# Halving the tanh on GpSimd before VectorE sums it

## The chip, the cores and the metric

The kernel runs on one core of a Trainium2 chip. The metric is the time of one execution in microseconds (us) on the device, as the median of several runs. Beside it stands a trace of one profiled execution, with every instruction of the engines: TensorE (PE, matmuls; PEld, its weight loads), VectorE (DVE), ScalarE (ACT), GpSimd (POOL) and SyncE (SP, which here only issues DMAs).

## The reference

Two blocks follow each other on `x` of 4 x 512 x 128. Each is attention times the silu of a mixture of eight experts, added to `x`. The change touches only the first block's attention, and of it the fitness of each row:

```python
attn = jnp.einsum('bhtd,bhsd->bhts', q, k) / np.sqrt(HD)      # 16 heads of 8
mask = ((j <= i) & (j >= i - WIN)).astype(attn.dtype)         # WIN = 64
masked_attn = attn * mask
gene_means = jnp.mean(jax.nn.sigmoid(masked_attn), axis=-1)
denom = gene_means + 0.5
sum_inv = jnp.sum(1.0 / denom, axis=2, keepdims=True)
gene_fitness = 1.0 / (denom * sum_inv)
weighted = masked_attn * gene_fitness[..., None]
logits = weighted + (1.0 - mask) * -10000000000.0
attn_w = jax.nn.softmax(logits, axis=-1)
```

The sigmoid is computed as a tanh of half the score. For each row and head the kernel needs the sum of the tanh over the 128 keys that the window can reach, and the maximum of the scores over the same keys.

## The kernel before

All engines follow hand-written lists. The outer loop runs over ten periods, the inner one over eleven steps `k` of a period; within a step every engine's list has a fixed order, written out as a row of `if`s. In period p, layer 0 does the first pass over batch `b0 = p - 1` (scores, tanh, maximum, sum) in steps 0 to 7, and the second pass (logits, exp, weighing with the values) over the batch before in steps 3 to 10. Layer 1 does the same from period 5 on. In between run the experts' groups of two tiles of 128 tokens, at fixed steps of the table `GROUP_AT` (for layer 0 from period 1, step 4 to period 3, step 4).

A piece of the first pass is 64 x 2 rows by 8 heads by 128 keys, a tile of 128 x 1024 in PSUM. TensorE makes the scores (`scores0`), ScalarE writes their tanh to SBUF (`tanh`), and VectorE reduces both (`reduce0`): the maximum from PSUM, which frees the bank for TensorE, and the sum from SBUF. There are 8 pieces a batch and 32 in all. The tanh tile `th`, a part of `pT`, has two buffers: the tanh of piece i waits for the sum of piece i - 2:

```python
ac.wait_ge(f.sc1, i + 1)
if i >= 2:
    ac.wait_ge(f.sum, i - 1)
```

After step 7 `inverse` turns the sums into 1/denom, and its result goes through TensorE, which adds over the rows, back to VectorE and ScalarE for the second pass.

GpSimd has few computations. It scatters the normalised rows, sorted by expert, to HBM (`scatter`, 16 DMAs, then the scaling of three weights of layer 1), loads the experts' weights two steps after a group's start (`load_weights`, behind a wait for that group's output `y`), gathers the experts' rows back four at a time (`gather`), and adds the residual (`residual`, behind a wait for VectorE's normalised rows). For batch 0 the join of both parts stands at step 2 of period 4, and the gather for the next batch comes right behind it on GpSimd's list. The first gather stands at step 6 of period 3.

In period 1 the next batch's projection shares the PSUM bank `M` with the first batch's values: `square_sums` (TensorE), `mean_square` (VectorE, step 3, line 1160), which frees the bank, `values0` (TensorE, step 3, line 559), and only then, at step 4, `pe_turn` of the first group (line 368), copied by ScalarE at line 399. `split` (lines 304 to 310) cuts q and k into three bf16 parts in steps 5 and 6.

Of the kernel before, what the change touches and what calls it, by code (L numbers as in the profile page):

```python
# [8 lines left out]
ALU = mybir.AluOpType  # L9
# [3 lines left out]
P = 128  # L13
D = 128
B, T = 4, 512
# [3 lines left out]
NU = T // 64  # L19
# [79 lines left out]
def block_kernel(nc, a, out, dbg):  # L99
    with ExitStack() as ctx:  # L100
# [329 lines left out]
        class First:  # L430
# [11 lines left out]
            kld0 = sem("a0_first_k_packed")  # L442
            sc1, th, sum, mx = sem("a0_scores"), sem("a0_tanh"), sem("a0_tanh_summed"), sem("a0_max")
            inv, tot, sinv = sem("a0_inverse"), sem("a0_inverse_summed"), sem("a0_inverse_total_read")
            fit, fT, fTs = sem("a0_fitness"), sem("a0_fitness_turned"), sem("a0_fitness_kept")
# [583 lines left out]
        def vector_program(dv):  # L1029
# [150 lines left out]
            def reduce0(b, n):  # L1180
                t, hf = n // 2, n % 2
                dv.wait_ge(f.th, NU * b + n + 1)
                nc.vector.tensor_reduce(gmx[b % 2][:, t, :].rearrange("p (a r) -> p a r", a=2)[:, :, 4 * hf:4 * hf + 4],  # L1183
                                        SLOT[PLACE["p1", 0, b, n]].rearrange("p (a j k) -> p a j k", a=2, k=P),
                                        AX.X, ALU.max).then_inc(f.mx, 1)
                nc.vector.tensor_reduce(tsum[:, t, :].rearrange("p (a r) -> p a r", a=2)[:, :, 4 * hf:4 * hf + 4],  # L1186
                                        th[:, n % 2, :].rearrange("p (a j k) -> p a j k", a=2, k=P),
                                        AX.X, ALU.add).then_inc(f.sum, 1)
# [188 lines left out]
            for p in PERIODS:  # L1377
                b0, b1, c = p - 1, p - 5, p - 7
                for k in range(STEPS):
# [49 lines left out]
                    if 0 <= b0 < B and k < NU:  # L1429
                        reduce0(b0, k)  # L1430
                    if 0 <= b1 < B and k < NU:
                        reduce1(b1, k)
# [27 lines left out]
        def gpsimd_program(po):  # L1460
# [8 lines left out]
            def scatter(L):  # L1469
                po.wait_ge(n_xn, NTT * (L + 1))  # L1470
                po.wait_ge(r_pos, L + 1)
                for t in range(NTT):
                    po.indirect_dma_start(out=sorted_x, out_offset=bass.IndirectOffsetOnAxis(ap=pos[:, t:t + 1], axis=0),  # L1473
                                          in_=xn[:, t * D:(t + 1) * D], in_offset=None).then_inc(r_sorted, 16)

            def gather(L, c):
# [58 lines left out]
            for p in PERIODS:  # L1535
                c = p - 7
                for k in range(STEPS):
# [4 lines left out]
                    if s - 2 in GROUP and GROUP[s - 2] % NG + 2 < NG:  # L1542
                        po.wait_ge(ex.y, GROUP[s - 2] + 1)
                        ex.load_weights(po, GROUP[s - 2] + 2)
                    if s - 2 == GROUP_AT[NG - 1]:
                        gather(0, 0)
# [267 lines left out]
```

## Time and profile before

| | |
|---|---|
| median of 3 runs | 577.97 us (577.71 to 587.45) |
| the profiled execution | 579.9 us, its span 578.2 us |
| TensorE busy | 425.0 us (74%) |
| VectorE busy | 380.5 us (66%) |
| ScalarE busy | 210.4 us (36%) |
| GpSimd busy | 125.9 us (22%) |
| sum of the tanh, line 1186 | 32 x 1.209 us = 38.7 us |
| maximum, line 1183 | 32 x 1.220 us = 39.0 us |

The span runs from the first to the last instruction of the trace; the execution's own time adds what lies around it. Busy shares are means over the whole span, over stages with different limits, so they tell little about which engine holds the others up. For that the timelines of single engines are read: a row there has a start, a duration, the instruction and, in brackets, how long the engine had been idle and what ended that.

### The profile page before, as it was taken

Reading aid. Unit: us, or ns where it says so; the run is one execution under the profiler, and the core shown is the slowest. Engines: PE = TensorE matmul, PEld = TensorE weight load, DVE = VectorE, ACT = ScalarE, POOL = GpSimd, SP = SyncE. Lnnn points to the kernel's source line nnn. Section 1 sums busy time; section 2 is a strip of 40 time slices with the busy share of each in tenths; the row PEclk is TensorE's granted clock in tenths of the full one; section 3 lists DMA queues with packets and bytes.
Section 4 is the critical chain, followed back from the end, with each engine's and each line's share of the span. In section 5 each row is a group of like instructions: output and inputs, shape, how many; then the busy total and the mean of one; then the engine's idle time right before and its main releaser. Section 6 shows DMA issues by size and latency. Waiting matters only on the chain.

```text
span 578.2 us, 15002 instructions
## 1 busy us (share of the span) xinstructions
PE 425.0 (74%) x6314; PEld 308.1 (53%) x6318; DVE 380.5 (66%) x914; ACT 210.4 (36%) x247; POOL 125.9 (22%) x150
## 2 busy tenths in 40 slices
PE   3765556878787848675859769748997888978816
PEld 1643446666565624433435356436787657875614
DVE  6657484488686687988885868736646644454346
ACT  2304420386546732460252332116510461108313
POOL 6237200100010020131513120731000300001470
PEclk9657695899799866685785766559888988879758
DMA  8665146856664042031530400644334533320112
GB/s 259 236 173 177 36 132 179 201 161 150 163 166 140 11 108 61 24 87 43 126 100 27 109 12 3 224 126 141 103 101 122 193 106 101 99 66 14 29 45 74
DMA packets 48935, 64.04 MB, mean 111 GB/s; under 512 B 9330, under 2 KB 40434, under 8 KB 48610
## 3 DMA queue, kind: packets, MB, share of 16 engines
q1 hardware_dynamic: 40660, 34.10, 21.9%
q0 software_dynamic: 8208, 28.99, 16.4%
q8 instruction: 50, 0.82, 0.6%
q14 instruction: 17, 0.14, 0.1%
HBM read 39.08 MB, written 8.06 MB: 82 GB/s over the span
## 4 chain that ended last, share of the span: by engine, by line
PE 45%; DVE 27%; issue 9%; POOL 9%; ACT 8%; DMA 2%; SPq 0%; DVEq 0%; ACTq 0%; POOLq 0%
PE ps_turn L390 9%; PE ps_turn L378 5%; POOL sorted_x L1473 5%; DVE tsum L1186 3%; DVE gm L1183 3%; PE ps_proj L806 3%; POOL moe L1481 3%; PE ps_score L734 2%; PE ps_score L795 2%; PE ps_proj L777 2%; PE ps_score L760 2%; PE ps_proj L664 2%; ACT pT L929 2%; DVE turned L1236 2%; DVE left L307 2%
## 5 line engine op out<-in xcount | busy, mean ns | idle before, releaser
L938 ACT ACTIVATE pT<-ps_score 128x1024 f32<-128x1024 f32 x64 | 65.3, 1024 | 135.5 <-PE ps_score L760 74.7
L390 PE MATMUL ps_turn<-wblock,xn 128*128 128x128 f32 x368 | 58.0, 323 | 11.4 <-ACT xn L404 10.7
L355 POOL DMA_DIRECT2D wblock<-in_L_we x38 | 20.5, 541 | 209.7 <-issue 209.7
L390 PEld LDWEIGHTS ps_turn<-wblock,xn 128*128 128x128 f32 x368 | 55.2, 237 | 13.6 <-ACT xn L404 12.5
L929 ACT ACTIVATE pT<-ps_score 128x1024 f32<-128x1024 f32 x32 | 32.7, 1023 | 64.7 <-PE ps_score L608 63.5
L378 PE MATMUL ps_turn<-xgT,wblock 128*128 128x128 f32 x368 | 50.9, 294 | 7.1 <-issue 5.6
L1183 DVE TENSOR_REDUCE gm<-ps_score 128x8 f32<-128x1024 f32 x32 | 39.0, 1220 | 25.0 <-ACT pT L929 24.8
L1287 DVE TENSOR_REDUCE gm<-ps_score 128x16 f32<-128x1024 f32 x32 | 38.9, 1215 | 22.0 <-PE ps_score L734 21.9
L378 PEld LDWEIGHTS ps_turn<-xgT,wblock 128*128 128x128 f32 x368 | 47.6, 207 | 9.8 <-issue 7.5
L1481 POOL DMA_INDIRECT moe<-sorted_y,pos x32 | 30.8, 964 | 53.8 <-DMA sorted_y<-ys 28.5
L425 DVE TENSOR_TENSOR ys<-ps_turn,wblock 128x256 f32<-128x256 f32 (+1 forms) x24 | 9.9, 412 | 47.1 <-PE ps_turn L390 47.1
L1473 POOL DMA_INDIRECT sorted_x<-xn,pos x32 | 31.4, 981 | 37.4 <-DVE pos L1119 28.3
L1186 DVE TENSOR_REDUCE tsum<-pT 128x8 f32<-128x1024 f32 x32 | 38.7, 1209 | 0.0
L1236 DVE STREAM_TRANSPOSE turned<-ps_proj 128x512 f32<-128x512 f32 x32 | 22.7, 708 | 13.6 <-PE ps_proj L777 11.4
L664 PE MATMUL ps_proj<-pT,v 128*32 128x256 f32 x256 | 27.3, 506 | 5.7 <-DVE turned L1236 5.0
L417 DVE TENSOR_SCALAR xn<-ps_turn,wblock 128x128 f32<-128x128 f32 x92 | 24.8, 342 | 5.5 <-PE ps_turn L378 5.5
L777 PE MATMUL ps_proj<-pT,v 128*18 128x64 f32 x1024 | 24.7, 247 | 1.1 <-ACT pT L938 1.0
L399 ACT ACTIVATE xgT<-ps_turn 128x256 f32<-128x256 f32 (+1 forms) x24 | 8.9, 370 | 43.7 <-PE ps_turn L368 43.7
L368 PE MATMUL ps_turn<-first,xg 128*128 128x128 f32 x46 | 11.8, 344 | 17.6 <-DMA xg<-sorted_x 15.9
L777 PEld LDWEIGHTS ps_proj<-pT,v 128*18 128x18 f32 x1024 | 18.4, 111 | 9.4 <-issue 5.3
L1466 POOL TENSOR_TENSOR rstd<-var,neghalf 128x8 f32<-128x8 f32 x4 | 6.7, 1677 | 71.1 <-DVE var L1048 71.1
L795 PE MATMUL ps_score<-sqk,third 128*128 128x512 f32 x32 | 18.3, 706 | 4.3 <-ACT pT L938 2.9
(270 smaller groups left out, 870.4 us busy)
## 6 DMA issues: line engine op xcount, KB each, us to landing
wblock<-in_L_we POOLq DMA_DIRECT2D x38, 578.0 KB, 5.2
wblock<-in_L_we SPq DMA_DIRECT2D x8, 578.0 KB, 4.5
qT<-xs SPq DMA_DIRECT2D x24, 128.0 KB, 2.6
q2raw<-xn SPq DMA_DIRECT2D x24, 128.0 KB
xg<-sorted_x SPq DMA_DIRECT2D x22, 128.0 KB, 2.5
sorted_y<-ys SPq DMA_DIRECT2D x22, 128.0 KB, 1.8
eq<-xs SPq DMA_DIRECT2D x18, 128.0 KB, 2.5
ek<-xl SPq DMA_DIRECT2D x18, 128.0 KB, 2.7
```

What stands on the lines that cost most here:

```text
L378: ins = te.matmul(bank[:, c * P:(c + 1) * P], w1[:, 2 * (g % 2) + n, c * P:(c + 1) * P], xgT[:, n, :], start=True, stop=True)
L390: ins = te.matmul(EX[:, n * P:(n + 1) * P], hT[:, n, c * P:(c + 1) * P], w2[:, 2 * (g % 2) + n, c * D:(c + 1) * D], start=(c == 0), stop=( ...
L664: ins = te.matmul(o, v0[b % 2][:, u, 32 * g:32 * g + 32], pT[:, n % 2, par * 512 + hf * 256:par * 512 + hf * 256 + 256], start=True, stop= ...
L777: ins = te.matmul(o, v[:, b % 2, m, 18 * h:18 * h + 18], pT[:, n % 2, 64 * h:64 * h + 64], start=True, stop=True)
L929: nc.scalar.activation(th[:, n % 2, :], SLOT[PLACE["p1", 0, b, n]], ACT.Tanh, scale=0.5).then_inc(f.th, 1)
L938: nc.scalar.activation(pT[:, n % 2, :], SLOT[PLACE["p2", L, b, u]], ACT.Exp).then_inc(s.p, 1)
L1183: nc.vector.tensor_reduce(gmx[b % 2][:, t, :].rearrange("p (a r) -> p a r", a=2)[:, :, 4 * hf:4 * hf + 4], SLOT[PLACE["p1", 0, b, n]].rear ...
L1186: nc.vector.tensor_reduce(tsum[:, t, :].rearrange("p (a r) -> p a r", a=2)[:, :, 4 * hf:4 * hf + 4], th[:, n % 2, :].rearrange("p (a j k) ...
L1236: nc.vector.transpose(turned[:, :], CT).then_inc(s.tb, 1)
L1287: nc.vector.tensor_reduce(gm[:, b % 2, :].rearrange("p (a m r) -> p a m r", a=2, m=NU)[:, :, m, :], SLOT[PLACE["p1", 1, b, m]].rearrange(" ...
L1473: po.indirect_dma_start(out=sorted_x, out_offset=bass.IndirectOffsetOnAxis(ap=pos[:, t:t + 1], axis=0), in_=xn[:, t * D:(t + 1) * D], in_o ...
L1481: po.indirect_dma_start(out=moe[:, t * D:(t + 1) * D], out_offset=None, in_=sorted_y, in_offset=bass.IndirectOffsetOnAxis(ap=pos[:, t:t + ...
```

## The change

A new function on GpSimd, `halve_tanh`, waits for the tanh of a piece and adds, for every row and head, the second 64 columns of the tanh to the first 64, in place. VectorE's sum then reads only the first 64 columns of each head. The sum has a function of its own, `sum_tanh`, which waits for GpSimd's new semaphore `half`. It is called one piece late: behind the maximum of piece k stands the sum of piece k - 1, and behind the last maximum of a period stand the last two sums.

```diff
--- before.py
+++ after.py
@@ -441,6 +441,7 @@
             qld, kld, q2ld = sem("a0_q_packed"), sem("a0_k_packed"), sem("a0_fit_q_packed")
             kld0 = sem("a0_first_k_packed")
             sc1, th, sum, mx = sem("a0_scores"), sem("a0_tanh"), sem("a0_tanh_summed"), sem("a0_max")
+            half = sem("a0_tanh_halved")
             inv, tot, sinv = sem("a0_inverse"), sem("a0_inverse_summed"), sem("a0_inverse_total_read")
             fit, fT, fTs = sem("a0_fitness"), sem("a0_fitness_turned"), sem("a0_fitness_kept")
             spread, q2 = sem("a0_fitness_spread"), sem("a0_fit_q")
@@ -1183,8 +1184,12 @@
                 nc.vector.tensor_reduce(gmx[b % 2][:, t, :].rearrange("p (a r) -> p a r", a=2)[:, :, 4 * hf:4 * hf + 4],
                                         SLOT[PLACE["p1", 0, b, n]].rearrange("p (a j k) -> p a j k", a=2, k=P),
                                         AX.X, ALU.max).then_inc(f.mx, 1)
+
+            def sum_tanh(b, n):
+                t, hf = n // 2, n % 2
+                dv.wait_ge(f.half, NU * b + n + 1)
                 nc.vector.tensor_reduce(tsum[:, t, :].rearrange("p (a r) -> p a r", a=2)[:, :, 4 * hf:4 * hf + 4],
-                                        th[:, n % 2, :].rearrange("p (a j k) -> p a j k", a=2, k=P),
+                                        th[:, n % 2, :].rearrange("p (a j k) -> p a j k", a=2, k=P)[:, :, :, 0:P // 2],
                                         AX.X, ALU.add).then_inc(f.sum, 1)
 
             def keep_values0(b):
@@ -1428,6 +1433,10 @@
                         join_windows(b1 - 2, 3)
                     if 0 <= b0 < B and k < NU:
                         reduce0(b0, k)
+                        if k >= 1:
+                            sum_tanh(b0, k - 1)
+                        if k == NU - 1:
+                            sum_tanh(b0, k)
                     if 0 <= b1 < B and k < NU:
                         reduce1(b1, k)
                     if 0 <= b0 < B and k == 7:
@@ -1472,6 +1481,11 @@
                 for t in range(NTT):
                     po.indirect_dma_start(out=sorted_x, out_offset=bass.IndirectOffsetOnAxis(ap=pos[:, t:t + 1], axis=0),
                                           in_=xn[:, t * D:(t + 1) * D], in_offset=None).then_inc(r_sorted, 16)
+
+            def halve_tanh(b, n):
+                po.wait_ge(f.th, NU * b + n + 1)
+                t4 = th[:, n % 2, :].rearrange("p (c z k) -> p c z k", c=8, z=2)
+                nc.gpsimd.tensor_tensor(t4[:, :, 0, :], t4[:, :, 0, :], t4[:, :, 1, :], ALU.add).then_inc(f.half, 1)
 
             def gather(L, c):
                 if c == 0:
@@ -1542,6 +1556,8 @@
                     if s - 2 in GROUP and GROUP[s - 2] % NG + 2 < NG:
                         po.wait_ge(ex.y, GROUP[s - 2] + 1)
                         ex.load_weights(po, GROUP[s - 2] + 2)
+                    if 0 <= p - 1 < B and k < NU:
+                        halve_tanh(p - 1, k)
                     if s - 2 == GROUP_AT[NG - 1]:
                         gather(0, 0)
                     if s in JOIN:
```

GpSimd's list at the start of period 1. `sorted_x<-xn,pos` are the scatters, `third` are the weights that are scaled, `wblock` the expert weights. Before:

```order
L1473 DMA sorted_x<-xn,pos 2944x128 x16
L1534 TENSOR_SCALAR third<-third 128x256
L1534 TENSOR_SCALAR third<-third 128x128
L1534 TENSOR_SCALAR third<-third 128x512
L354 TENSOR_LOAD expert
L354 ISA x2
L355 ISA
L355 DMA wblock<-in_L_we 128x1156
```

and after:

```order
L1482 DMA sorted_x<-xn,pos 2944x128 x16
L1548 TENSOR_SCALAR third<-third 128x256
L1548 TENSOR_SCALAR third<-third 128x128
L1548 TENSOR_SCALAR third<-third 128x512
L1488 TENSOR_TENSOR pT<-pT 128x8x64 x6
L354 TENSOR_LOAD expert
L354 ISA x2
L355 ISA
L355 DMA wblock<-in_L_we 128x1156
```

The adds of pieces 0 to 5 now stand between the scaling and the first load of expert weights.

VectorE's list at the same place (`bout`, `fold` belong to the bias of layer 1; `gm` is the maximum, `tsum` the sum, `rmsn` the mean square of the next batch). Before:

```order
L1273 TENSOR_TENSOR bout<-ps_proj,third 128x128
L1275 COPY fold<-fold 128x1
L1183 TENSOR_REDUCE gm<-ps_score 128x2x4
L1186 TENSOR_REDUCE tsum<-pT 128x2x4
L1183 TENSOR_REDUCE gm<-ps_score 128x2x4
L1186 TENSOR_REDUCE tsum<-pT 128x2x4
L1183 TENSOR_REDUCE gm<-ps_score 128x2x4
L1186 TENSOR_REDUCE tsum<-pT 128x2x4
L1160 TENSOR_SCALAR rmsn<-ps_proj 128x128
L1183 TENSOR_REDUCE gm<-ps_score 128x2x4
L1186 TENSOR_REDUCE tsum<-pT 128x2x4
```

and after:

```order
L1278 TENSOR_TENSOR bout<-ps_proj,third 128x128
L1280 COPY fold<-fold 128x1
L1184 TENSOR_REDUCE gm<-ps_score 128x2x4 x2
L1191 TENSOR_REDUCE tsum<-pT 128x2x4
L1184 TENSOR_REDUCE gm<-ps_score 128x2x4
L1191 TENSOR_REDUCE tsum<-pT 128x2x4
L1161 TENSOR_SCALAR rmsn<-ps_proj 128x128
L1184 TENSOR_REDUCE gm<-ps_score 128x2x4
L1191 TENSOR_REDUCE tsum<-pT 128x2x4
```

The sum of piece 0 has moved behind the maximum of piece 1, ahead of the maximum of piece 2, and so on; the mean square now stands behind the sum of piece 1 instead of that of piece 2.

GpSimd's list around the first two gathers (`moe<-sorted_y`), at the end of period 3 and in period 4 (`rstd` and `s_out` are the join's root and residual). Before:

```order
L355 DMA wblock<-in_L_we 128x1156
L1481 DMA moe<-sorted_y,pos 128x128 x4
L1466 TENSOR_TENSOR rstd<-var,neghalf 128x8
L1490 TENSOR_TENSOR s_out<-xn,bout 128x512
L1481 DMA moe<-sorted_y,pos 128x128 x4
L1466 TENSOR_TENSOR rstd<-var,neghalf 128x8
```

and after:

```order
L355 DMA wblock<-in_L_we 128x1156
L1488 TENSOR_TENSOR pT<-pT 128x8x64 x5
L1495 DMA moe<-sorted_y,pos 128x128 x4
L1488 TENSOR_TENSOR pT<-pT 128x8x64 x4
L1475 TENSOR_TENSOR rstd<-var,neghalf 128x8
L1504 TENSOR_TENSOR s_out<-xn,bout 128x512
L1495 DMA moe<-sorted_y,pos 128x128 x4
L1488 TENSOR_TENSOR pT<-pT 128x8x64 x5
```

The add of piece 7 of period 3 stands behind the first gather, with those of pieces 0 to 2 of period 4 after it; the adds of pieces 3 to 7 of period 4 stand behind the join's root, residual and gather. On VectorE's list the half sum of piece 3 there follows the maximum of piece 4, and the maximum of piece 5 comes next.

## Rows read from the trace of the kernel before

**Rows 1.** Busy time of the engines, and the chain that ended last, by line

```profile
PE 425.0 (74%) x6314; PEld 308.1 (53%) x6318; DVE 380.5 (66%) x914; ACT 210.4 (36%) x247; POOL 125.9 (22%) x150
...
by line: issue 9.4%; PE ps_turn L390 9.1%; PE ps_turn L378 5.4%; POOL sorted_x L1473 5.1%; DVE tsum L1186 3.4%; DVE gm L1183 3.1%; PE ps_proj L806 3.0%; POOL moe L1481 2.6%; PE ps_score L734 2.4%; PE ps_score L795 2.3%; PE ps_proj L777 2.1%
```

**Rows 2.** The page's groups of tanh, maximum and sum: busy us, mean ns, idle before

```profile
L929 ACT ACTIVATE pT<-ps_score 128x1024 f32<-128x1024 f32 x32 | 32.7, 1023 | 64.7 <-PE ps_score L608 63.5
...
L1183 DVE TENSOR_REDUCE gm<-ps_score 128x8 f32<-128x1024 f32 x32 | 39.0, 1220 | 25.0 <-ACT pT L929 24.8
...
L1186 DVE TENSOR_REDUCE tsum<-pT 128x8 f32<-128x1024 f32 x32 | 38.7, 1209 | 0.0
```

**Rows 3.** Single lines: count, duration ns min/median/max, first and last start

```profile
L1490 POOL TENSOR_TENSOR s_out<-xn,bout x4: 1260/1266/1272, 245.0 to 339.4; 128x512 f32<-128x512 f32 x4
...
L1512 POOL TENSOR_TENSOR s_out<-s_out,third x4: 1267/1272/1647, 393.4 to 562.8; 128x512 f32<-128x512 f32 x4
...
L1112 DVE TENSOR_REDUCE tiles<-left x2: 286/286/286, 35.7 to 357.8; 128x8 f32<-128x128 f32 x2
```

**Rows 4.** GpSimd's timeline from 38 us: start, duration, line

```profile
38.60 1.07 POOL L1473 DMA_INDIRECT sorted_x<-xn,pos  x1 [8.32 <-DVE pos L1119]
...
58.69 3.06 POOL L1534 TENSOR_SCALAR third<-third 128x256 f32<-128x256 f32 x3
```

**Rows 5.** The other engines' timelines, 50 to 66 us

```profile
50.49 0.28 DVE L1160 TENSOR_SCALAR rmsn<-ps_proj 128x128 f32<-128x128 f32 x1
...
51.19 3.20 PE L559 MATMUL ps_proj<-second,xnT 128*128 128x32 f32 x14
62.19 0.69 PE L368 MATMUL ps_turn<-first,xg 128*128 128x128 f32 x2 [7.81 <-DMA xg<-sorted_x]
...
62.91 0.38 ACT L399 ACTIVATE xgT<-ps_turn 128x256 f32<-128x256 f32 x1 [11.43 <-PE ps_turn L368]
...
65.66 1.23 DVE L1183 TENSOR_REDUCE gm<-ps_score 128x8 f32<-128x1024 f32 x1 [10.11 <-ACT pT L929]
```

**Rows 6.** VectorE's and GpSimd's timelines at the end of period 2

```profile
146.25 0.41 DVE L425 TENSOR_TENSOR ys<-ps_turn,wblock 128x256 f32<-128x256 f32 x1
...
149.05 0.53 POOL L355 DMA_DIRECT2D wblock<-in_L_we  x1 [0.63 <-issue]
...
149.35 0.23 DVE L1203 TENSOR_TENSOR inv<-tsum,second 128x64 f32<-128x64 f32 x1
```

**Rows 7.** The same at the end of period 3

```profile
208.32 0.28 DVE L425 TENSOR_TENSOR ys<-ps_turn,wblock 128x128 f32<-128x128 f32 x1
...
214.52 0.23 DVE L1203 TENSOR_TENSOR inv<-tsum,second 128x64 f32<-128x64 f32 x1
...
214.84 0.96 POOL L1481 DMA_INDIRECT moe<-sorted_y,pos  x1 [0.30 <-issue]
```

**Rows 8.** The same in period 4

```profile
245.05 1.27 POOL L1490 TENSOR_TENSOR s_out<-xn,bout 128x512 f32<-128x512 f32 x1 [2.91 <-DVE xn L1064]
...
250.32 0.95 POOL L1481 DMA_INDIRECT moe<-sorted_y,pos  x1 [0.30 <-issue]
...
246.45 1.21 DVE L1186 TENSOR_REDUCE tsum<-pT 128x8 f32<-128x1024 f32 x1
249.15 1.22 DVE L1183 TENSOR_REDUCE gm<-ps_score 128x8 f32<-128x1024 f32 x1 [1.49 <-ACT pT L929]
```

**Rows 9.** The two engines' timelines near the program's end

```profile
562.83 1.65 POOL L1512 TENSOR_TENSOR s_out<-s_out,third 128x512 f32<-128x512 f32 x1 [1.23 <-DVE sqq L1346]
...
562.67 0.68 DVE L1138 SCALAR_TENSOR_TENSOR moe<-xrT,moe 128x512 f32<-128x512 f32 x1
563.39 1.64 DVE L1139 TENSOR_TENSOR s_out<-moe,s_out 128x512 f32<-128x512 f32 x1
```

**Rows 10.** ScalarE and VectorE at 70 us

```profile
69.13 1.03 ACT L929 ACTIVATE pT<-ps_score 128x1024 f32<-128x1024 f32 x1 [3.50 <-PE ps_score L608]
...
70.36 0.69 DVE L307 TENSOR_TENSOR left<-xsT,xs 128x512 f32<-128x512 f32 x1
```

## The prediction

> **What bounds the kernel now.** I read the chain that ended last first, then the groups of instructions behind its entries, then the timelines of VectorE, ScalarE, GpSimd and TensorE over layer 0's attention (about 43 to 262 us), which alone is touched. The chain gives 3.4% of 578.2 us, 19.7 us, to the sum of the tanh on VectorE [rows 1]; its entries last about 1.16 us each, so 17 of the 32 sums [rows 2] lie on it. The reader should see in it that no engine is the bound for long: the chain goes VectorE, ScalarE, TensorE and back, since each engine works down a list in fixed order. What lies on one list ahead of an instruction that another engine waits for is therefore as important as the instruction's length.
>
> **What VectorE saves.** A sum over 128x1024 takes 1.209 us [rows 2], a reduction over 128x128 takes 0.286 us [rows 3]. The straight line between them is 1.03 ns a column, and gives 0.68 us for 512 columns: 0.53 us saved, 16.9 us of busy time for 32. On the chain it is at most 17 x 0.53 = 9.0 us. I count 13 of the 17. Two belong to the last piece of periods 2 and 3, where a wait named below takes over; the last piece of period 4 runs two half sums back to back, 1.36 for 1.21 us; and one in period 1, at 79 us, has a wait of 4.8 us for weights behind it. **13 x 0.53 = -6.9 us.** The row cannot show whether runs of 64 columns with a gap cost more; the bounds for a sum are 0.29 and 1.21 us.
>
> **What GpSimd adds.** Each piece gets an add of 128x512, in place, both operands in SBUF. The nearest rows are its two adds of the same size at 1.27 us [rows 3]; with a gap 1.3 us. 32 are 41 us on an engine that is busy for 125.9 of 578.2 us [rows 1], so its load is no concern. Its list is. The add waits its turn there behind work that before had nobody but DMAs waiting for it; the half sum waits for the add on VectorE's list; and behind the half sum stand VectorE's next steps, and the tanh two pieces on, which overwrites the same buffer. In most steps the half sum comes one step after its add, some 5 us, which covers the 1.3 us and also a load of weights. Four places are not covered.
>
> **Place 1, the start.** GpSimd issues 16 scatters from 38.60 us and then scales three weights until 58.69 + 3.06 = 61.75 [rows 4]. Attention's first pieces run meanwhile: before, VectorE passed piece 1 and its next step, the mean square, at 50.49, and TensorE did the values by 54.39 [rows 5]. In the new order VectorE stands at the half sum of piece 0. Add 61.8 to 63.1; half sum to 63.8; tanh of piece 2, which waited for it, 1.02 us [rows 2], to 64.9; maximum 1.22 us to 66.1; half sum of piece 1 to 66.8; mean square 0.28 us to 67.1. TensorE's values stand behind that, as they use the bank that it frees: from the mean square's end to theirs was 54.39 - 50.77 = 3.6 us, so 70.7. On TensorE's list only then comes the transpose of the experts' first rows, which ran at 62.19 when the rows arrived; ScalarE's copy of it at 62.91 and the rest of the chain follow [rows 5]. **+8.5 us.** Before, this engine time was free, as all waited for the scatter.
>
> **Place 2, piece 7 of period 2.** Here a load of two weights stands ahead of the add. It waits for the expert output at 146.25 and its second issue ends at 149.58 [rows 6]. Add to 150.9, half sum to 151.6; the inverse of the sums started at 149.35. **+2.3 us.** Piece 7 has no step between its add and its half sum, only a maximum and a half sum.
>
> **Place 3, piece 7 of period 3.** The first four gathers end at 214.84 + 0.96 = 215.80 [rows 7]; they cannot move up, as they wait for the last expert output at 208.32 to be stored. Add to 217.2, half sum to 217.9, against an inverse at 214.52. **+3.4 us.**
>
> **Place 4, piece 3 of period 4.** The residual starts at 245.05, when VectorE has normalised batch 0, and the next four gathers end at 251.27 [rows 8]. Add to 252.7, half sum to 253.4. The tanh of piece 5 needs this buffer: 1.02 us more, and the maximum of piece 5 comes at 254.45 instead of 249.15, where VectorE had slept 1.49 us already. **+5.3 us.**
>
> **Both engines at SBUF.** Where GpSimd's add runs beside a VectorE operation with two SBUF operands, the trace shows that they exclude each other: VectorE's multiply of 128x512, 0.69 us alone (the subtraction in [rows 10]), took 1.64 us beside the add at 562.83, which itself took 1.65 after VectorE's earlier operation [rows 9]. So an add that starts inside VectorE's splitting of q and k may hold it for 1.64 - 0.69 = 0.95 us. The tanh of piece 5 ends at 70.2, just ahead of such a subtraction at 70.36 [rows 10]; I find seven such meetings over the four periods (piece 5 of period 1, pieces 4 and 6 of period 2, pieces 5 and 6 of periods 3 and 4). Bounds 0 and 7 x 0.95 = 6.6 us; I take the middle, 3.0, as the meetings depend on tenths of a microsecond and all times shift.
> The Trainium skill (SBUF — State Buffer, SBUF: two separate sides) says that GpSimd and a VectorE instruction with two SBUF inputs take a shared port pair as an exclusive lock for a whole instruction; by that rule, the trace agrees, at 1.64 against 0.69 us, and every meeting would cost its full share, which is rival (a) below.
>
> **The sum.** 8.5 + 2.3 + 3.4 + 5.3 = 19.5; less 6.9; plus 3.0: +15.6 us. The new expert output ahead of place 2 comes some 0.5 us sooner, which takes off as much: **+15 us**. The chain's later parts, layer 1 and its experts, wait for layer 0's end and keep their length. The profiled execution took 579.9 us for a span of 578.2, 1.9 above the median; I add to the median: 577.97 + 15 = **593.0 us**.
>
> **The rivals.** (a) Every meeting at SBUF costs its full share: +12.6 + 6.6, less 0.5, is +18.7, 596.7 us. For: the one row at 563 us; against: an add that comes second waits itself and costs nobody. (b) The start is half absorbed. During the wait TensorE stands idle, but ahead of the transpose only the values are left, and behind it other steps could run sooner, as pieces 0 to 3 are then fully done; if half of 8.5 is won back, 593.0 - 4.2, or with no meetings either, about 586 us. Against: the lists of TensorE and VectorE have a fixed order. (c) Not slower, the other side: VectorE's list is the bound and the adds are hidden. Its place is the 17 sums on the chain; its price -9.0 us, 569.0 us, within 2%. For: these sums are on the chain, and GpSimd is idle three quarters of the time. It decides for no change or better once the four places together cost under 9 us, that is, when VectorE reaches the half sums later than I read. Against: the scatter's rows leave no room at place 1. (d) The change doesn't do what it says: runs of 64 columns take as long as 128, nothing is saved, and the time is 593 + 6.9 = 600 us. (e) All 32 sums count, -16.9, 561 us.
>
> **How the numbers follow.** Forecast 0.50, (a) 0.17, (b) 0.18, (c) 0.10, (d) 0.03, (e) 0.02. 2%, 11.6 us, is about what a measurement of this kernel can tell from no change, so slower begins at 589.5. The forecast, (a) and (d) lie above it, and a little of (b) does: slower 0.71. (c) and most of (b) are within: 0.27. Faster 0.02. The range reaches over the forecast, (a) and the better part of (b): 584 to 600.
>
> **What the profile would show.** Place 1: GpSimd's first add after 61 us, and a wait of VectorE for it of 15 us or more; the transpose of the first expert rows at about 70.7 instead of 62.19. Places 2 to 4: waits of VectorE for GpSimd of about 1 to 2, 2 to 4 and 6 us, just after the last load, the gathers and the gathers again. The half sum at 0.68 us, the add at 1.27. Operations of 0.69 us with two SBUF operands (the splits) with a mean above that would show the meetings, a mean of 0.69 their absence. The prediction is wrong if the transpose stands near 62 us, or if layer 0's attention ends less than 10 us later than at 262.

## The result, and the profile after

The changed kernel takes **598.12 us** (median of 10 runs, 594.29 to 600.31), the kernel before 580.0 us beside it (10 runs, 576.76 to 587.45). The ratio is 1.0314, with an interval from 1.0273 to 1.0354: 18.1 us slower. The forecast was 593.0 us, 15 us slower. Of the 5.1 us between forecast and result, 2.0 are the kernel before, whose median had stood at 577.97 us over three runs, and 3.1 are the change. A ratio here leaves out runs more than 1.5% above the fastest of their kernel.

The page of the changed kernel, its busy time and two of its groups, which answer to [rows 1] and [rows 2]:

```profile
PE 424.5 (71%) x6314; PEld 304.4 (51%) x6318; DVE 369.4 (62%) x914; ACT 210.5 (35%) x247; POOL 167.0 (28%) x182
...
L1488 POOL TENSOR_TENSOR pT<-pT 128x512 f32<-128x512 f32 x32 | 40.9, 1283 | 61.1 <-ACT pT L930 60.9
...
L1191 DVE TENSOR_REDUCE tsum<-pT 128x8 f32<-128x512 f32 x32 | 21.6, 678 | 28.2 <-POOL pT L1488 28.2
```

VectorE's sums fell from 38.7 to 21.6 us, the 17 us that the change was to save, and the kernel lost as much. The last column tells where: before, the sum never waited; now it waits 28.2 us for GpSimd. VectorE's whole busy time fell by 11.1 us only, so 6 us went to something else on that engine.

The waits of layer 0's attention, 36 to 290 us (us in total, times, longest):

```profile
DVE tsum L1191 <- POOL pT L1488: 28.2, 6, 15.8
ACT pT L930 <- DVE tsum L1191: 25.5, 4, 16.3
DVE gm L1184 <- ACT pT L930: 24.7, 20, 2.1
```

and of the kernel before:

```profile
DVE gm L1183 <- ACT pT L929: 24.8, 14, 10.1
```

Six waits of the sum, one of them 15.8 us, and behind it the tanh, which waits for the sum to give its buffer back. The third row has the same total as before, but 20 waits instead of 14: the tanh now comes late for the maximum more often, and a little each time.

**Place 1.** The timeline of the changed kernel around the first add, GpSimd, VectorE and TensorE in turn (start, duration, line, idle before). The first scatter starts at 36.85 us here and at 38.60 before [rows 4], so 1.75 us go on top of each time of this kernel when it is set against one of before.

```profile
36.85 1.07 POOL L1482 DMA_INDIRECT sorted_x<-xn,pos  x1 [8.32 <-DVE pos L1120]
...
56.95 3.06 POOL L1548 TENSOR_SCALAR third<-third 128x256 f32<-128x256 f32 x3
59.99 2.47 POOL L1488 TENSOR_TENSOR pT<-pT 128x512 f32<-128x512 f32 x2
...
61.27 0.69 DVE L1191 TENSOR_REDUCE tsum<-pT 128x8 f32<-128x512 f32 x1 [15.75 <-POOL pT L1488]
...
64.84 0.28 DVE L1161 TENSOR_SCALAR rmsn<-ps_proj 128x128 f32<-128x128 f32 x1
...
65.54 3.20 PE L560 MATMUL ps_proj<-second,xnT 128*128 128x32 f32 x14
68.55 0.67 PE L368 MATMUL ps_turn<-first,xg 128*128 128x128 f32 x2
```

The adds begin when the scaling of the weights ends, VectorE has slept 15.75 us, and its mean square, TensorE's values and the transpose of the first expert rows follow one another. The transpose waits for nothing any more: the rows that it slept 7.81 us for [rows 5] have long arrived. From the first scatter it is 31.70 us, where it was 23.59: 8.1 us later.

**Places 2 to 4, and a fifth.** The half sums that waited, and what came just before and after them on GpSimd and VectorE, in order of time (L425 is the last expert output ahead of the place):

```profile
88.25 0.57 POOL L355 DMA_DIRECT2D wblock<-in_L_we  x1 [1.23 <-issue]
88.84 2.50 POOL L1488 TENSOR_TENSOR pT<-pT 128x512 f32<-128x512 f32 x2
...
90.15 0.69 DVE L1191 TENSOR_REDUCE tsum<-pT 128x8 f32<-128x512 f32 x1 [1.10 <-POOL pT L1488]
91.37 0.69 DVE L1191 TENSOR_REDUCE tsum<-pT 128x8 f32<-128x512 f32 x1 [0.53 <-POOL pT L1488]
...
152.06 0.41 DVE L425 TENSOR_TENSOR ys<-ps_turn,wblock 128x256 f32<-128x256 f32 x1
...
154.86 0.55 POOL L355 DMA_DIRECT2D wblock<-in_L_we  x1 [0.62 <-issue]
...
156.74 0.69 DVE L1191 TENSOR_REDUCE tsum<-pT 128x8 f32<-128x512 f32 x1 [1.62 <-POOL pT L1488]
157.46 0.22 DVE L1208 TENSOR_TENSOR inv<-tsum,second 128x64 f32<-128x64 f32 x1
...
218.13 0.28 DVE L425 TENSOR_TENSOR ys<-ps_turn,wblock 128x128 f32<-128x128 f32 x1
...
224.63 0.95 POOL L1495 DMA_INDIRECT moe<-sorted_y,pos  x1 [0.30 <-issue]
...
226.90 0.69 DVE L1191 TENSOR_REDUCE tsum<-pT 128x8 f32<-128x512 f32 x1 [3.14 <-POOL pT L1488]
227.62 0.23 DVE L1208 TENSOR_TENSOR inv<-tsum,second 128x64 f32<-128x64 f32 x1
...
262.86 0.95 POOL L1495 DMA_INDIRECT moe<-sorted_y,pos  x1 [0.31 <-issue]
263.83 2.49 POOL L1488 TENSOR_TENSOR pT<-pT 128x512 f32<-128x512 f32 x2
...
265.14 0.69 DVE L1191 TENSOR_REDUCE tsum<-pT 128x8 f32<-128x512 f32 x1 [6.06 <-POOL pT L1488]
266.98 1.23 DVE L1184 TENSOR_REDUCE gm<-ps_score 128x8 f32<-128x1024 f32 x1 [1.15 <-ACT pT L930]
```

Each wait at places 2 to 4 ends one add behind the end of the load, of the gathers, and of the gathers again. The two waits at 90 and 91 us, 1.6 us in all, are the end of period 1, which the forecast had passed over. It is a fifth place of the same kind as place 2: a load of two weights ends at 88.82, and the adds of pieces 6 and 7 begin at 88.84, one behind the other. The kernel before has that load at the same spot, ahead of its inverse of the sums at 83.60:

```profile
80.94 0.57 POOL L355 DMA_DIRECT2D wblock<-in_L_we  x1 [0.85 <-issue]
```

**Meetings at SBUF.** VectorE's splits of q and k, by group, over 62 to 282 us (busy us, mean ns, idle), first before, then after:

```profile
L307 DVE TENSOR_TENSOR left<-xsT,xs 128x512 f32<-128x512 f32 x3 | 2.1, 691 | 0.1
L308 DVE CAST xs<-left 128x512 bf16<-128x512 f32 x4 | 1.7, 426 | 0.1
...
L304 DVE CAST xl<-k 128x512 bf16<-128x512 f32 x4 | 1.7, 424 | 0.1
```

```profile
L307 DVE TENSOR_TENSOR left<-xsT,xs 128x512 f32<-128x512 f32 x3 | 3.2, 1064 | 0.1
...
L304 DVE CAST xl<-k 128x512 bf16<-128x512 f32 x4 | 2.8, 693 | 0.1
...
L308 DVE CAST xs<-left 128x512 bf16<-128x512 f32 x4 | 2.7, 665 | 0.1
L307 DVE TENSOR_TENSOR left<-q,xs 128x512 f32<-128x512 f32 x1 | 1.7, 1731 | 0.0
```

The same instructions, same shapes: 1.1 us more for the first, 1.1 for the cast of k, 1.0 for that of the remainder, 1.0 for the single one (0.69 alone). It is two subtractions and three casts that met an add. That is 4.2 us of the 6 that VectorE's busy time tells of; the rest is no meeting, as most of it is there with a tiny add too (365.0 us busy, below). In the timeline of the changed kernel the longest of them stand beside an add:

```profile
76.69 1.27 POOL L1488 TENSOR_TENSOR pT<-pT 128x512 f32<-128x512 f32 x1 [3.37 <-ACT pT L930]
...
76.70 1.81 DVE L307 TENSOR_TENSOR left<-xsT,xs 128x512 f32<-128x512 f32 x1
...
209.50 1.38 DVE L308 CAST xs<-left 128x512 bf16<-128x512 f32 x1
```

The subtraction came 0.01 us behind the add and stood 1.12 us longer than its own 0.69; the cast began inside an add of 209.24 us. Layer 0's attention ends later by 17.9 us on the clock of each trace, 19.6 from the first scatter: the inverse of the sums of the last batch stands at 262.31 before and here at

```profile
280.17 0.22 DVE L1208 TENSOR_TENSOR inv<-tsum,second 128x64 f32<-128x64 f32 x1
```

### The profile page after: what moved, and what is told of

Read it like the earlier page. It is cut to its first block, busy times and chain, and to the rows that moved or that the text cites. A ratio compares the mean times of both kernels' runs of the same rounds, so it can differ in the third digit from the quotient of the medians.

```text
span 594.0 us, 15034 instructions
## 1 busy us (share of the span) xinstructions
PE 424.5 (71%) x6314; PEld 304.4 (51%) x6318; DVE 369.4 (62%) x914; ACT 210.5 (35%) x247; POOL 167.0 (28%) x182
## 4 chain that ended last, share of the span: by engine, by line
PE 45%; DVE 24%; POOL 12%; issue 10%; ACT 7%; DMA 2%; POOLq 0%; SPq 0%; DVEq 0%; ACTq 0%
PE ps_turn L390 8%; PE ps_turn L378 7%; POOL sorted_x L1482 5%; POOL moe L1495 4%; PE ps_proj L807 2%; PE ps_score L735 2%; PE ps_score L796 2%; DVE left L307 2%; PE ps_score L761 2%; DVE turned L1241 2%; PE ps_proj L778 2%; DVE tsum L1191 2%; PE ps_proj L665 2%; ACT pT L939 2%; DVE gm L1184 1%
## 5 line engine op out<-in xcount | busy, mean ns | idle before, releaser
L939 ACT ACTIVATE pT<-ps_score 128x1024 f32<-128x1024 f32 x64 | 65.4, 1024 | 133.9 <-PE ps_score L761 73.5
L390 PE MATMUL ps_turn<-wblock,xn 128*128 128x128 f32 x368 | 59.7, 330 | 12.1 <-ACT xn L404 11.4
L390 PEld LDWEIGHTS ps_turn<-wblock,xn 128*128 128x128 f32 x368 | 56.6, 242 | 14.4 <-ACT xn L404 13.5
L378 PE MATMUL ps_turn<-xgT,wblock 128*128 128x128 f32 x368 | 53.4, 303 | 10.0 <-issue 7.0
L1488 POOL TENSOR_TENSOR pT<-pT 128x512 f32<-128x512 f32 x32 | 40.9, 1283 | 61.1 <-ACT pT L930 60.9
L378 PEld LDWEIGHTS ps_turn<-xgT,wblock 128*128 128x128 f32 x368 | 49.9, 216 | 12.8 <-issue 8.9
L1184 DVE TENSOR_REDUCE gm<-ps_score 128x8 f32<-128x1024 f32 x32 | 39.1, 1221 | 24.8 <-ACT pT L930 24.7
L1292 DVE TENSOR_REDUCE gm<-ps_score 128x16 f32<-128x1024 f32 x32 | 38.9, 1216 | 21.8 <-PE ps_score L735 21.7
L425 DVE TENSOR_TENSOR ys<-ps_turn,wblock 128x256 f32<-128x256 f32 (+1 forms) x24 | 9.8, 410 | 50.8 <-PE ps_turn L390 50.8
L1191 DVE TENSOR_REDUCE tsum<-pT 128x8 f32<-128x512 f32 x32 | 21.6, 678 | 28.2 <-POOL pT L1488 28.2
L778 PE MATMUL ps_proj<-pT,v 128*18 128x64 f32 x1024 | 23.4, 239 | 1.2 <-ACT pT L939 1.1
L640 PE MATMUL ps_score<-masks 64*128 64x512 bf16 x64 | 17.1, 482 | 4.8 <-DMA q2raw<-xn 2.8
```

What stands on the lines that cost most here:

```text
L378: ins = te.matmul(bank[:, c * P:(c + 1) * P], w1[:, 2 * (g % 2) + n, c * P:(c + 1) * P], xgT[:, n, :], start=True, stop=True)
L390: ins = te.matmul(EX[:, n * P:(n + 1) * P], hT[:, n, c * P:(c + 1) * P], w2[:, 2 * (g % 2) + n, c * D:(c + 1) * D], start=(c == 0), stop=( ...
L778: ins = te.matmul(o, v[:, b % 2, m, 18 * h:18 * h + 18], pT[:, n % 2, 64 * h:64 * h + 64], start=True, stop=True)
L939: nc.scalar.activation(pT[:, n % 2, :], SLOT[PLACE["p2", L, b, u]], ACT.Exp).then_inc(s.p, 1)
L1292: nc.vector.tensor_reduce(gm[:, b % 2, :].rearrange("p (a m r) -> p a m r", a=2, m=NU)[:, :, m, :], SLOT[PLACE["p1", 1, b, m]].rearrange(" ...
L1488: nc.gpsimd.tensor_tensor(t4[:, :, 0, :], t4[:, :, 0, :], t4[:, :, 1, :], ALU.add).then_inc(f.half, 1)
```

## The experiments

Theory A is the forecast's: the cost sits at a few places, where the add waits its turn on GpSimd's list, and the meetings at SBUF are small beside it. Theory B spreads the cost over all 32 pieces, by the add itself and what it does to its neighbours. Ratios are to the kernel before on the same chip. The experiments with a rule for "whole" pieces have ten lines more, so their line numbers are ten higher or so.

**Batch 0 as before** (place 1 undone, and with it the end of period 1). A whole piece is summed over all 128 columns a head, right behind its own maximum, and has no add.

```
+def whole(b, n):
+    return b == 0
+def halved(b, n):
+    return sum(not whole(i // NU, i % NU) for i in range(NU * b + n + 1))
...
-                dv.wait_ge(f.half, NU * b + n + 1)
+                w = P if whole(b, n) else P // 2
+                if w < P:
+                    dv.wait_ge(f.half, halved(b, n))
...
-                        if k >= 1:
+                        if k >= 1 and not whole(b0, k - 1):
                             sum_tanh(b0, k - 1)
-                        if k == NU - 1:
+                        if k == NU - 1 or whole(b0, k):
                             sum_tanh(b0, k)
```

> Batch 0 is summed as before the change (128 columns on VectorE, behind its maximum, no add on GpSimd); batches 1 to 3 as in the changed kernel. Theory A, the list of GpSimd: the wait behind the scatters goes, so the transpose of the first expert rows comes back by the 8.1 us by which it moved, one meeting at SBUF of 1.1 us goes too, and 1.1 us of savings in period 1 are lost: +18 becomes about +10 us, a ratio of 1.017 to the kernel before. Theory B, the cost is spread over the 32 adds and their meetings with VectorE at SBUF: a quarter of it goes, about +14 us, 1.024.

Measured 588.35 us, 1.0156 (1.0096 to 1.0216). Eight of 32 pieces took away half of the loss, 9.2 us, which B does not give. They hold place 1, the waits at the end of period 1 and one meeting. The transpose of the first expert rows is back where it was, 23.49 us behind the first scatter (at 39.86 here), and again waits for its rows:

```profile
63.35 0.69 PE L378 MATMUL ps_turn<-first,xg 128*128 128x128 f32 x2 [7.87 <-DMA xg<-sorted_x]
```

**The gathers later** (places 3 and 4). The first four gathers stand behind the add of piece 7 of period 3; the residual and the next four, one to a step, behind the adds of period 4. `gather_one` issues a single gather.

```
-                    if s - 2 == GROUP_AT[NG - 1]:
+                    if s - 3 == GROUP_AT[NG - 1]:
                         gather(0, 0)
                     if s in JOIN:
                         root_norm(1, JOIN[s])
+                    if s - 1 in JOIN and JOIN[s - 1] == 0:
+                        residual(0)
+                    if 1 <= s - JOIN_AT[0] <= NT:
+                        gather_one(0, 1, s - JOIN_AT[0] - 1)
+                    if s in JOIN and JOIN[s] > 0:
```

> The changed kernel with GpSimd's list in another order: the first gather stands one step later, behind the add of piece 7 of period 3, and the join's residual stands behind the add of piece 3 of period 4, its four gathers one a step over steps 3 to 6 and not in a row. Theory A: places 3 and 4 go, 3.1 and 6.1 us of VectorE's waits for GpSimd: about +10 us, 1.017. The waits of VectorE for GpSimd fall from 28.2 to about 19 us. Theory B: the adds and meetings are all still there, so about +18 us, 1.031.

Measured 590.61 us, 1.0197 (1.0144 to 1.025), 6.8 us less than the changed kernel, where the forecast had 8.7 for the two places. The long waits there are gone:

```profile
DVE tsum L1191 <- POOL pT L1488: 18.2, 3, 16.2
```

But the adds moved too, into other splits:

```profile
L310 DVE TENSOR_TENSOR xl<-left,xl 128x512 bf16<-128x512 f32 x4 | 3.7, 937 | 0.1
L308 DVE CAST xs<-left 128x512 bf16<-128x512 f32 x4 | 3.6, 904 | 0.1
```

The first is 0.98 us longer than alone, the second 1.91 instead of 0.96, the single one of 1.04 is gone, and the other splits are unchanged: 5.1 us of lengthening instead of 4.2. The move also brought the add of piece 3 of period 4 beside a sum of 128x4 on VectorE (`rboth`), which took 1.23 us at 257.21 where it takes 0.16 otherwise, 1.07 us more. Together they come to the 1.9 us that are missing, though the measurement itself is open by 3 us either way.

**A tiny add.** The add covers 8 of its 512 columns, one a head, so it has its place on the list and its wait, but hardly a length. It leaves most of the second half out of each sum.

```
-                nc.gpsimd.tensor_tensor(t4[:, :, 0, :], t4[:, :, 0, :], t4[:, :, 1, :], ALU.add).then_inc(f.half, 1)
+                nc.gpsimd.tensor_tensor(t4[:, :, 0, 0:1], t4[:, :, 0, 0:1], t4[:, :, 1, 0:1], ALU.add).then_inc(f.half, 1)
```

> GpSimd's add covers only the first column of each head's half (128x8 in place of 128x512), so part of the sum is left out; all waits and all lists are those of the changed kernel. Theory A: the places remain, each shorter by about 1.2 us (4.8 in all), and the meetings, 4.2 us in the trace of the changed kernel, are gone: +18 becomes about +9 us, 1.016. VectorE still waits 14 us or more for GpSimd at the start. Theory B, length and meetings of the adds are the cost: near or under 1.00. If meetings cost nothing, 1.023.

Measured 586.8 us, 1.013 (1.0053 to 1.0208). With the work of the add all but gone and the sum just as short, the kernel is still 7.5 us slower than before: that is the place on the list and the late order (priced below), less the saving. The add takes 0.25 us, 21.7 of the 28.2 us of waits stay, and the splits are back at their length:

```profile
L1488 POOL TENSOR_TENSOR pT<-pT 128x8 f32<-128x8 f32 x32 | 7.8, 248 | 78.5 <-ACT pT L930 78.3
```

```profile
DVE tsum L1191 <- POOL pT L1488: 21.7, 3, 14.6
```

The other 10.6 us (with intervals of 4 us on either side) go with the length of the adds. The traces account for them by 4.2 in meetings and 6.2 for the six half sums that waited, 1.03 us for each (1.28 less 0.25).

**The half sum alone.** 64 columns a head are summed at the old place, right behind the maximum, with no add. It leaves half of each head's columns out of the sum.

```
-                dv.wait_ge(f.half, NU * b + n + 1)
...
-                        if k >= 1:
-                            sum_tanh(b0, k - 1)
-                        if k == NU - 1:
-                            sum_tanh(b0, k)
+                        sum_tanh(b0, k)
...
-                        halve_tanh(p - 1, k)
```

> VectorE sums only 64 of each head's 128 columns, at the place where the sum stood before the change; GpSimd adds nothing and nobody waits for it, so half of the sum is left out. It prices what the shorter sum alone is worth. Theory A: 17 sums of the chain at 0.53 us, at most -9.0 us, 13 of them -6.9 us: a ratio of 0.984 to 0.988. Rival: other work takes the sums' place on the chain, and the ratio is 0.995 or more.

Measured 0.9851 (0.9777 to 0.9926), 8.6 us faster. The ratio is what the three runs beside the profiled one give, 565.94 to 573.34 us at granted clocks of 0.773 to 0.794, against six of the kernel before at 0.772 to 0.787; the profiled run took 559.82 us at 0.81. By the medians of all runs, 568.53 against 579.56 us, it would be 11.0 us. So part of the gain may be the clock and not the sum (some 1.9 of the 8.6 us, by the line given for the clock in the last section), and its size is the least certain of the terms. The forecast's 6.9 is inside the interval, and so are its 9.0 for all sums on the chain.

**The late sum alone.** The whole sum of 128 columns, no add, but one piece later, as in the changed kernel.

```
-                dv.wait_ge(f.half, NU * b + n + 1)
-                                        th[:, n % 2, :].rearrange("p (a j k) -> p a j k", a=2, k=P)[:, :, :, 0:P // 2],
+                                        th[:, n % 2, :].rearrange("p (a j k) -> p a j k", a=2, k=P),
...
-                        halve_tanh(p - 1, k)
```

> VectorE sums all 128 columns as before, but one piece late, as in the changed kernel; no add on GpSimd. It prices the new order by itself: the tanh of piece n now waits until the maximum of piece n - 1 and the sum of piece n - 2 are done. Theory A: this costs about 1 us a period where only the first pass runs (steps 0 to 2) and no more than 4 us in all, a ratio of 1.000 to 1.007. Rival: the late sum itself is the cost, 1.02 or more.

Measured 583.83 us over 12 runs, 1.0064 (1.003 to 1.0098): 3.7 us slower, and resolved. VectorE does the same work and waits for nobody new, yet its maximum waits longer for the tanh, 30.5 us in 20 waits of layer 0's attention instead of 24.8 in 14. From the timeline of this kernel in period 4:

```profile
237.95 1.22 DVE L1184 TENSOR_REDUCE gm<-ps_score 128x8 f32<-128x1024 f32 x1 [1.40 <-ACT pT L930]
239.09 1.21 DVE L1190 TENSOR_REDUCE tsum<-pT 128x8 f32<-128x1024 f32 x1
241.44 1.23 DVE L1184 TENSOR_REDUCE gm<-ps_score 128x8 f32<-128x1024 f32 x1 [1.15 <-ACT pT L930]
```

The sum at 239.09 ends at 240.3; only then may the tanh two pieces on overwrite that buffer, 1.0 us, and the maximum at 241.44 sleeps 1.15 us for it. In the old order the buffer was free one maximum sooner, and the tanh ran beside that maximum. The same 1.15 us stands at 266.98 in the changed kernel's rows above.

**All four places eased.** Whole pieces where a place was: pieces 0 to 3 of period 1 and the last of each period; and the gathers later. 24 pieces are still halved.

```
+    return (b == 0 and n < 4) or n == NU - 1
```

> The changed kernel with all four places eased: pieces 0 to 3 of period 1 and piece 7 of every period are summed whole by VectorE, as before the change, and the gathers stand as in the run with the later gathers. 24 pieces are still halved. Theory A: 8.1 + 2.3 + 3.4 + 5.3 us go, the meetings of about 4 us and the savings remain: about -1 us, 0.998. Theory B: 24 of 32 adds are left, so at least +10 us, 1.017.

Measured 579.26 us over 12 runs, 0.9997 (0.9962 to 1.0032). This settles the main question: three quarters of the adds are still there, and the loss of 18 us is gone, as VectorE hardly waits for GpSimd. These runs had a higher granted clock than those of the changed kernel, 0.782 on the mean against 0.769, which may be some 3.6 of the 18.4 us between the two.

```profile
L1203 DVE TENSOR_REDUCE tsum<-pT 128x8 f32<-128x512 f32 (+1 forms) x32 | 25.6, 810 | 0.7 <-POOL pT L1500 0.7
```

It also shows what the idea is worth without its places: 24 sums are shorter by 12.7 us together and no gain is measured.

**Twelve pieces only,** 0 to 3 of periods 2 to 4, where no split of q and k stands beside the add; the gathers later.

```
+    return b == 0 or n >= 4
```

> As the run before, but halved only in pieces 0 to 3 of periods 2 to 4, 12 pieces, which never run beside the splitting of q and k. Theory A: neither places nor meetings are left, and 12 sums save some 3.5 us on the chain: 0.994. If the late order eats that, 1.000.

The median of all 12 runs is 579.72 us, that of before 581.1 (29 runs): 0.998. The ratio, 0.9933 (0.9883 to 0.9983), rests on the faster half of these runs. So no loss, and a gain of 1 to 4 us at most. The splits have their old length, 692, 424 and 426 ns, and the sum never waits. One meeting was left all the same: the sum of 128x4 took 1.23 us at 244.68, beside the add of piece 3 of period 4.

**Thirteen pieces, summed at once.** Halved are pieces that were read to have no load, scatter or gather ahead of the add and no split beside it; some 8 of the 13 sums lay on the chain of before. The half sum stands right behind its own maximum, not one piece late, and the gathers stand later.

```
+    return (b, n) not in ((0, 7), (1, 0), (1, 2), (2, 1), (2, 3), (2, 4), (2, 7), (3, 0), (3, 1), (3, 2), (3, 3), (3, 4), (3, 7))
...
-                        if k >= 1 and not whole(b0, k - 1):
-                            sum_tanh(b0, k - 1)
-                        if k == NU - 1 or whole(b0, k):
-                            sum_tanh(b0, k)
+                        sum_tanh(b0, k)
```

> 13 pieces are halved by GpSimd, those with no weight load, scatter or gather ahead of the add and no splitting beside it: piece 7 of period 1, pieces 0 and 2 of period 2, pieces 1, 3, 4, 7 of period 3, pieces 0 to 4 and 7 of period 4; all others are summed whole. Each sum stands right behind its own maximum, as before the change, so nothing is late; the gathers stand as in the run with the later gathers. The add (1.27 us) runs beside the maximum (1.22 us), so VectorE should wait 0.1 to 0.3 us for it and save some 0.3 us a piece: some 8 of these sums were on the chain, so -2 to -3 us, 0.995. If the wait eats the saving, 1.000.

Measured 581.05 us over 12 runs, 1.0008 (0.9968 to 1.0048): no gain, where 0.995 was expected. The wait column has the reason, 5.6 us of idle time ahead of 13 sums that save 6.9:

```profile
L1203 DVE TENSOR_REDUCE tsum<-pT 128x8 f32<-128x512 f32 x13 | 8.9, 684 | 5.6 <-POOL pT L1497 4.6
...
246.47 0.69 DVE L1203 TENSOR_REDUCE tsum<-pT 128x8 f32<-128x512 f32 x1 [2.29 <-POOL pT L1497]
```

The add (1.27 us) and the maximum (1.22) both begin when the tanh ends, so that ten of the half sums waited only about 0.1 us each. The other 4.6 us are three adds that GpSimd's list held back once more: one by a load of weights (0.41 us), one by the root of the join, 1.68 us long (1.91), and one by the residual and a gather (2.29, the row above).

**The gathers later, in the kernel before.** A control for the move of the gathers, with no halving; the edit is the one shown for the gathers, made to the kernel before.

> The kernel before with nothing changed but GpSimd's list: the later gathers and the residual of the run with the later gathers, no halving. It tells what this order does by itself. Expected 1.000, as nobody waited for these gathers. If their earlier place mattered, 1.003 or more, and the runs that contain it are understated by as much.

The median is 582.1 us over 12 runs, beside 580.5 for the kernel before. One run took 570.49 us and the other eleven 579.79 to 585.64, so no interval is given; by the medians it is 1.003. It did not help by itself, and a small cost stays open.

**The adds aside.** The kernel before, with 32 adds of 128x512 on GpSimd at the changed kernel's places, on other data, into a buffer that nobody reads. Each waits for its tanh, and no engine but GpSimd waits for it.

```
+            def add_aside(b, n):
+                po.wait_ge(f.th, NU * b + n + 1)
+                if b + n > 0:
+                    po.wait_ge(f.half, NU * b + n)
+                nc.gpsimd.tensor_tensor(moe[:, 3 * T:4 * T], W["L1_mw2"], W["L1_mw2"], ALU.add).then_inc(f.half, 1)
...
+                    if 0 <= p - 1 < B and k < NU:
+                        add_aside(p - 1, k)
```

> The kernel before, and beside it GpSimd makes 32 adds of 128x512 at the places of the halving, behind the same waits for the tanh, with an input and an output that nobody else uses; VectorE sums whole and waits for no add. It prices the meetings at SBUF and the load on GpSimd by themselves. Theory A: 3 to 5 us, 1.005 to 1.009, with VectorE's splits lengthened by about 1 us in four to seven places. If meetings are hidden by slack, 1.000; if they are the whole cost, 1.03.

Measured 593.38 us, 1.0232 (1.0186 to 1.0277), some 13 us, and the expectation was far off. Adds that nobody waits for cost more than half of what the change costs. By group, in that kernel, 62 to 282 us:

```profile
L307 DVE TENSOR_TENSOR left<-xsT,xs 128x512 f32<-128x512 f32 x3 | 3.6, 1204 | 0.1
...
L1204 DVE TENSOR_TENSOR inv<-tsum,second 128x64 f32<-128x64 f32 x4 | 3.4, 853 | 0.1
```

All of VectorE's lengthened instructions together are 8.7 us here, about twice the changed kernel's. The inverse of the sums, 0.22 us, takes 0.85 on the mean, as two of the four met the add of piece 7, which a load had held back until VectorE's sum was done. VectorE and GpSimd of that kernel, in period 2 and at its end:

```profile
117.56 1.05 POOL L1481 TENSOR_TENSOR moe<-third 128x512 f32<-128x512 f32 x1
...
117.64 1.21 DVE L1187 TENSOR_REDUCE tsum<-pT 128x8 f32<-128x1024 f32 x1
...
153.37 1.41 DVE L1204 TENSOR_TENSOR inv<-tsum,second 128x64 f32<-128x64 f32 x1
...
153.64 1.05 POOL L1481 TENSOR_TENSOR moe<-third 128x512 f32<-128x512 f32 x1
```

The first pair is the opposite case: the sum began 0.08 us behind an add and kept its 1.21 us. In the changed kernel the half sum waits for the add, so the inverse can't meet it (0.22 us in all four). That is why the 13 us aren't a term of the change. Some 5 us of them have no row: the granted clock of these runs was 0.765 on the mean against 0.775 for the kernel before, which may be 2.8 us; the rest is open.

## Why the prediction came out as it did

**The four places** (19.5 us in the sum) stand, each by its row, some a little smaller than said. Place 1, forecast 8.5: 8.1 in the trace, 9.2 by the run with batch 0 whole, which also drops a meeting, the waits at the end of period 1 and the late order there. Its shape was as worked out: first add at 59.99 + 1.75 = 61.7 us on the clock of before, a wait of 15.75 us, the transpose at 70.3 where 70.7 was said. Place 2, 2.3: the wait is 1.62 us, within the 1 to 2 named, and from the last expert output ahead of it (152.06 against 146.25) to the inverse (157.46 against 149.35) it is 5.40 us instead of 3.10, so 2.3 it is. That expert output itself comes 7.6 us later, where the transpose came 8.1: the 0.5 us that the forecast took off. Place 3, 3.4: a wait of 3.14, and the inverse is 9.5 us behind the last expert output where it was 6.2, so 3.3. Place 4, 5.3: a wait of 6.06; period 4 lost 4.8 us from inverse to inverse. All four by the run that eases them: 1.0314 less 0.9997, 18.4 us, some 3.6 of which may be the clock.

**A fifth place was missed.** The forecast took a load of weights to be covered by the step between an add and its half sum, and priced it only at the end of period 2. At the end of period 1 the same load stands ahead of the adds of pieces 6 and 7, in the kernel before too (its second issue at 80.94, the inverse at 83.60), and cost 1.6 us of waits.

**The half sum and the add** have the length worked out, 0.678 and 1.28 us on the mean; runs of 64 columns with a gap cost nothing, so rival (d) falls.

**The saving was mis-sized: "13 x 0.53 = -6.9".** Two things are in it that the forecast did not part. The shorter sum alone gives -8.6 us (-12.9 to -4.3). The late order that the add needs costs +3.7 us (+1.7 to +5.7), and for this the forecast had no term: it priced the waiting at four places, and took the order in the other 28 pieces as free, though it had counted that tanh at places 1 and 4. It read how long VectorE has to spare before the half sum, and not that ScalarE's tanh two pieces on had lost the maximum that it used to run beside. The net is -4.9, 2.0 us less than forecast.

**The meetings were mis-sized too: "+3.0", the middle of 0 and 6.6.** They are 4.2 us, in the splits of q and k as said, but of the seven subtractions only two met an add, for 2.2 us; three casts with one input did too, for 2.0, and the forecast had not counted casts.

From the runs, 18.4 for the places, 3.7 for the order, 4.2 for the meetings and -8.6 for the shorter sum make 17.7 us, beside 18.1 measured. Each is open by 2 to 4 us, and they overlap: the run of four places also drops the halving, the late order and the last wait of eight pieces, adds the meeting of 1.07 us, and had the higher clock. So that the sum comes out so near is in part luck. The forecast's +15 us owes something to luck as well. By the same runs it was too high by the places (1.1 us) and the saving (1.7 us) and too low by the order (3.7 us) and the meetings (1.2 us), and these errors partly cancel.

**The rivals.** (a), all meetings in full, 18.7 us: nearest in size, but the meetings cost 4.2 and not 6.6, and the late order makes up the rest. (b) falls: nothing of the start was won back, the transpose stands at 70.3. (c), not slower: VectorE did reach the half sums as early as read. (e): even the shorter sum alone gives half of its 16.9.

No version here beats the kernel before beyond doubt: eased, 0.9997; at once, 1.0008; twelve pieces, 0.998 by the medians of all runs.

## What to carry to other kernels

Before work goes to an idle engine, read what stands ahead of it on that engine's list at that moment: GpSimd was busy for 22% of the time and still held VectorE up for 15.75 us, because 16 scatters and a scaling were in front; later, four gathers gave 3.14 us more, and a residual with four gathers 6.06. A reduction that is put one piece later, so that a helper's work is hidden, keeps its buffer one piece longer; look for the engine that writes that buffer next, and price the order by itself with the same work and no helper. And count an add on GpSimd as time of VectorE's as well, wherever VectorE's adds, subtractions and casts work from SBUF to SBUF.

## What the runs showed of the hardware

A cast with one input and one output in SBUF is held up by GpSimd's add as a subtraction with two is: the cast of the remainder, 0.43 us alone, took 1.38 us at 209.50, and those of k 0.69 on the mean where they took 0.42. The forecast had looked for meetings only at instructions with two SBUF operands. The Trainium skill (SBUF — State Buffer, SBUF: two separate sides) names, beside those with two SBUF inputs, VectorE operations in a two-port performance mode as ones that take the shared port pair; that the cast of 512 columns takes 0.43 us, where the subtraction takes 0.69, would fit such a mode, and the trace agrees that it is blocked.

A reduction with one input in SBUF was not held up in any row here: the sum over 1024 columns that began inside an add at 117.64 us took 1.21 us, as without one [rows 2], all 32 sums beside the adds aside took 1.20 or 1.21, and the half sum has a mean of 678 ns in the changed kernel and of 675 with no add at all.

Short additions are held up as long as long ones: the sum of 128x4, 0.16 us alone, took 1.23 us beside an add, and the inverse's first step, 0.22 us alone, took 1.41.

A run's time goes with the mean clock that TensorE was granted: the kernel before took 575.4 us at 0.789 and 585.0 at 0.763. A straight line through its 59 runs beside the experiments gives 2.8 us for 0.01 of the clock; that is an estimate, and whether a kernel's own waits bring the clock down is not separated. The two runs are 9.6 us apart, more than most single terms here, so terms under 1% were taken from 12 runs each, and a single profile's position of a late instruction is good to 3 us or so. The kernel before with the gathers later, which has the same instructions up to there, reached its last expert output of period 3 172.54 us behind the first scatter instead of 169.72, 2.8 us later.

Adds on GpSimd that nobody waits for cost 13 us, 8.7 of them visible as longer VectorE instructions.
